# adj's rows of attention's second tile loaded into the idle ring while V is made

## The diff under test

adj's rows of tile 1 go to a buffer that lies over the four ring buffers, after the ring's last use in the stage before (ring_used at RING3), and not into prob1 after v_done. The scores of tile 1 read them there and write their results into prob1. ACT's first two writes of the ring in attention wait until all four of tile 1's scores have read it. The order of DVE's and ACT's instructions in the first step of attention changes too: three of tile 1's scores stand before the first step, its fourth stands behind the first two block transposes and ahead of the first ring_lo, and ACT makes tile 1's four exponentials before the ring's third and fourth parts.

```diff
+    adj_second = at("adj_second", [P, N], f32, REG_R)
...
             def adj_load(i, j):
-                sp.dma_start(prob[j][:, :], adj[ds(i * P, P), :]).then_inc(adj_in[j], 16)
+                place = adj_second if isinstance(i, int) and i == 1 else prob[j]
+                sp.dma_start(place[:, :], adj[ds(i * P, P), :]).then_inc(adj_in[j], 16)
...
             adj_load(0, 0)
+            sp.wait_ge(ring_used, RING3)
+            adj_load(1, 1)
+
             sp.wait_ge(v_done, NT)
-            adj_load(1, 1)
             blocks(0, 0)
...
             def p_hi(t, q):
                 act.wait_ge(pt_ready, NQ * t + q + 1)
+                if isinstance(t, int) and t == 0 and q < 2:
+
+                    act.wait_ge(s_ready, 2 * NQ)
                 act.wait_ge(ring_used, NQ * t + RING3 + q - 1)
...
-                if first_group and r == 0:
-                    p_hi(0, 2)
-                    exps(1, 1, range(0, 2))
-                    p_hi(0, 3)
-                    exps(1, 1, range(2, NQ))
-                    return
...
                 s = prob[j][:, n * D:(n + 1) * D]
-                nc.vector.scalar_tensor_tensor(s, Z[n][:, :], cbias[:, ds(t, 1)], s,
+                second = isinstance(t, int) and t == 1
+                if second and n == 0:
+
+                    dve.wait_ge(v_done, NT)
+                nc.vector.scalar_tensor_tensor(s, Z[n][:, :], cbias[:, ds(t, 1)],
+                                               adj_second[:, n * D:(n + 1) * D] if second else s,
                                                ALU.add, ALU.mult).then_inc(s_ready, 1)
...
-            for n in (0, 1):
+            for n in range(3):
                 score(1, 1, n)
...
                     p_blocks(0, 0, 0)
                     p_blocks(0, 1, 0)
-                    p_lo(0, 0)
-                    score(1, 1, 2)
-                    p_lo(0, 1)
-                    p_blocks(0, 2, 0)
                     score(1, 1, 3)
                     row_max(1, 1)
+                    p_lo(0, 0)
+                    p_blocks(0, 2, 0)
+                    p_lo(0, 1)
                     p_blocks(0, 3, 0)
                     row_sum(0, 0)
+                    score(2, 0, 0)
                     p_lo(0, 2)
-                    score(2, 0, 0)
+                    score(2, 0, 1)
                     p_lo(0, 3)
-                    score(2, 0, 1)
                     return
```

More of the change, by code:

```diff
@@ L779, in q_hi, with exps @@
                                          bias=qbias[:, a:a + 1]).then_inc(qt_hi, 1)
-            def exps(t, j, parts=range(NQ)):
+            def exps(t, j):
                 act.wait_ge(nmax_ready, t + 1)
-                for b in parts:
+                for b in range(NQ):
                     part = prob[j][:, b * D:(b + 1) * D]
```

## The program it belongs to

```python
h = relu(layernorm(x))                      # eps 1e-5
x = x + graph_convolution(h, adj)           # 2048 x 2048 matrices times h
h = relu(layernorm(x))
q = h @ W_q.T + b_q ; k = h @ W_k.T + b_k ; v = h @ W_v.T + b_v
z = (q @ k.T) / sqrt(512) * adj
z = where(z == 0, -10000, z)
x = x + relu(softmax(z, axis=1) @ v)
```

## Baseline

| what | before |
|---|---|
| median of 3 runs | 867.41 us (866.78 to 868.29) |
| profiled execution, its own time | 867.16 us |
| its span | 865.4 us |
| PE busy | 841.1 us (97%) |
| DVE busy | 543.7 us (63%) |
| ACT busy | 256.6 us (30%) |
| share of PE in the chain that ended last | 86% |
| DMA, in that chain | 4% |
| granted TensorE clock | 0.998 of full speed |

### One profiled run, no edit

The page is one execution under the profiler, slowest core; times in us unless marked ns, Lnnn a source line. Parts: engine busy times, 40 slices in busy tenths (PEclk is TensorE's granted clock), DMA queues, the critical chain, the costliest instruction groups (busy, mean ns, idle before and its releaser), DMA issues.

```text
span 865.4 us, 11383 instructions
## 1 busy us (share of the span) xinstructions
PE 841.1 (97%) x3834; PEld 707.4 (82%) x3834; DVE 543.7 (63%) x1025; ACT 256.6 (30%) x508; POOL 91.4 (11%) x63
## 2 busy tenths in 40 slices
PE   4899999999999999999999999999999999999998
PEld 3787888888888888888899977888888888888886
DVE  2885533345477888888555466666663666666674
ACT  1554422234232222222212122312233122312242
POOL 0675000000002222222200000000000000000000
PEclk9999999999999999999999999999999999999999
DMA  9960004000278989885210455515555455515571
GB/s 344 386 243 0 1 1 145 0 0 0 42 130 170 170 170 170 171 170 121 74 49 0 92 103 122 121 67 118 122 122 109 74 121 121 118 53 123 123 117 49
DMA packets 175044, 95.90 MB, mean 111 GB/s; under 512 B 136864, under 2 KB 144800, under 8 KB 172960
## 3 DMA queue, kind: packets, MB, share of 16 engines
q1 hardware_dynamic: 166368, 91.51, 46.4%
q10 hardware_dynamic: 8640, 3.94, 1.7%
HBM read 66.33 MB, written 8.39 MB: 86 GB/s over the span
## 4 chain that ended last, share of the span: by engine, by line
PE 86%; DMA 4%; DVE 3%; SPq 3%; POOL 1%; issue 1%; ACT 1%; ACTq 0%; DVEq 0%
PE bank L258 28%; PE bank L260 28%; PE bank L259 28%; SPq L269 3%; DMA P_blk<-prob 2%; DMA S<-in_adj 2%; DVE P_T L879 1%; POOL H L1331 1%; ACT prob L785 0%; DVE S L917 0%; DVE bn L900 0%; SPq L277 0%; PE bank L414 0%; DVE prob L1171 0%; PE bank L396 0%
## 5 line engine op out<-in xcount | busy, mean ns | idle before, releaser
L258 PE MATMUL bank<-V,ring_hi 128*128 128x512 f32 x256 | 100.0, 391 | 4.0 <-DVE ring_lo L884 4.0
L258 PE MATMUL bank<-G_hi,ring_hi 128*128 128x512 f32 x256 | 101.9, 398 | 0.4 <-DVE G_lo L944 0.4
L260 PE MATMUL bank<-G_hi,ring_lo 128*128 128x512 f32 x256 | 99.8, 390 | 0.0
L258 PE MATMUL bank<-U,ring_hi 128*128 128x512 f32 x256 | 99.7, 389 | 0.0
L259 PE MATMUL bank<-G_lo,ring_hi 128*128 128x512 f32 x256 | 99.7, 389 | 0.0
L259 PE MATMUL bank<-V,ring_hi 128*128 128x512 f32 x256 | 99.6, 389 | 0.0
L260 PE MATMUL bank<-HT,q_T 128*128 128x512 f32 x256 | 99.6, 389 | 0.0
L260 PE MATMUL bank<-V,ring_lo 128*128 128x512 f32 x256 | 99.6, 389 | 0.0
L258 PE MATMUL bank<-HT,q_T 128*128 128x512 f32 x256 | 99.6, 389 | 0.0
L259 PE MATMUL bank<-HT,q_T 128*128 128x512 f32 x256 | 99.6, 389 | 0.0
L260 PE MATMUL bank<-U,ring_lo 128*128 128x512 f32 x256 | 99.6, 389 | 0.0
(11 more groups left out here) (131 smaller groups left out, 1453.3 us busy)
## 6 DMA issues: line engine op xcount, KB each, us to landing
S<-in_adj SPq DMA_DIRECT2D x16, 1024.0 KB, 14.5
A_blk<-in_adj SPq DMA_DIRECT2D x64, 256.0 KB, 5.2
prob<-in_adj SPq DMA_DIRECT2D x16, 1024.0 KB, 4.8
P_blk<-prob SPq DMA_DIRECT2D x60, 256.0 KB, 6.9
H<-in_x SPq DMA_DIRECT2D x4, 1024.0 KB, 14.1
x_in<-in_x SPq DMA_DIRECT2D x16, 256.0 KB, 2.6
x_scratch<-x_out SPq DMA_DIRECT2D x16, 256.0 KB, 2.1
x_in<-x_scratch SPq DMA_DIRECT2D x16, 256.0 KB, 2.7
```

The lines of the kernel that those rows point to most:

```text
L258: nc.tensor.matmul(pe_out, hi_l, hi_r, start=first, stop=False)
L260: return nc.tensor.matmul(pe_out, lo_l, hi_r, start=False, stop=last)
```

## Timing with the edit

New time over old: 0.9941, so faster.

| | before | after |
|---|---|---|
| median | 867.51 us (6 runs, 866.78 to 869.95) | 862.41 us (6 runs, 862.21 to 862.55) |
| ratio to before | 1 | 0.9941 (95%: 0.9931 to 0.9951) |
| profiled execution, its span | 867.16 us, 865.4 us | 862.44 us, 860.6 us |

The kernel is 5.1 us faster.

The account below looks back on a forecast made before the run. The prediction took TensorE to bound the kernel, busy for 97% of the span. Stalls of 1.9 and 2.0 us sum to 3.9 us, less a few tenths 3.6 us, giving 863.8 us, between 863.0 and 866.0.

Parts of the forecast that it names:

- The first stall: TensorE's wait for ring_lo in tile 0's products with V; claimed to vanish with DVE's earlier scores and transposes, winning 1.9 us.
- The second stall: TensorE's wait for ring_lo in tile 1's products with V, 2.0 us; claimed covered, its chain coming 5.2 us sooner.
- The sum of 3.9 us: Both TensorE stalls at the start of attention, 1.9 us and 2.0 us, claimed as all that can be won.
- A few tenths off for thin margins and new waits: Deduction from the 3.9 us won at the start of attention, for thin margins and more waits, leaving 3.6 us.
- The base: The kernel before as the forecast read it: P_blk issued behind a 1 MB load at 487.3, transposed at 500.4.
- The way to the other side: In attention's first tiles, P_blk landing only at 499 to 500 makes new stalls of about 4 us: 867.6 us.

## Review

### Why the prediction was right in its causes and too small in its size

The main cause of the 5.1 us (863.8 us forecast, 862.41 measured): TensorE no longer stands still for a ring_lo in the first two tiles' products with V. Undisturbed matmuls start 0.227 us apart. Counting what their starts lie further apart than that, the kernel before lost 4.64 us there in its first profile, 5.38 and 4.60 in two more; the changed kernel lost none. TensorE's own work is the same (841.1 and 841.8 us busy).

- *The first stall goes because DVE's chain starts earlier.* Right, to 0.2 us. Forecast: scores at 489.7, 492.4 and 495.1, transposes until 499.2, first ring_lo until 501.9, third until 507.9. Measured: 489.8, 492.5, 495.3; 499.3; 502.0; 507.8. P_blk landed at 497.27, just behind the 495 to 497 of the forecast, which cost nothing, as DVE was busy until then. TensorE began the products at 503.2.
- *The second stall goes because P_blk is free sooner for tile 1.* Right. Its DMAs were issued at 505.0 and not at 510.1. With these DMAs alone held back to 509.7 a stall came back at that place, 4.2 us as worked out beforehand, and with the clock's part behind it the kernel took 868.3 us.
- *The sum of 3.9 us.* Here the prediction failed: the two stalls, put at 1.9 and 2.0 us, were mis-sized. It took the idle times of the wait table for the cost. They are counted from the modelled end of a matmul, 389 ns after its start, while undisturbed matmuls start 227 ns apart; and the first matmul after a stall took 0.34 us to the next start. By starts the two stalls and a small delay beside them were 4.64 us. Both distances could be read from the trace of the kernel before.
- *A few tenths off for thin margins and new waits, 3.6 us.* Also wrong: this term was 0.3 us and should have been nothing. The margin at the third ring_lo was about 0.9 us (ready at 507.8, wanted 24 matmuls or 5.4 us after 503.2), and no wait appeared.
- *The base.* The forecast started from one execution's trace. In the kernel before P_blk goes behind a 1 MB load and was transposed at 500.4, 501.3 and 499.9 in three profiles; the late one had 0.8 us more of gaps. That is part of the scatter of the kernel before, and it goes with the change as well. A gain of 4.6 us would have made the forecast 862.8 us, 5.1 was measured. The last 0.5 us is not taken apart: stalls that were longer in some executions than in the one read, and perhaps the clock (below).
- *The way to the other side, P_blk at 499 to 500 and new stalls.* It did not happen (497.3), but its mechanism is real: with P_blk held back to 500.7 in the changed kernel the time was 866.2 us.

Which part of the change does it? With the new order alone and the load in its old place the time was 866.6 us, so the early load carries 4.2 of the 5.1 us; in the one profile of that kernel 2.7 us of this are extra distances between matmuls. With the load early but P_blk of tile 0 as late as before it was 866.2 us, nearly the same loss (2.5 us of stall, and 1.7 us of lower clock behind it in the profile). So what counts in the early load is that P_blk's DMAs stand first in the queue when V is done; early scores without it win little, 0.5 us by the medians and 0.3 us by the distances between matmuls. ACT's order is needed too: with the third ring part ahead of the exponentials again, P_blk of tile 1 came 3 us later and the kernel took 865.2 us. These losses overlap and do not add up. The opposite half was not tried: P_blk first and adj's rows behind it. Nor could the early load run with DVE's old order, where the first ring_lo stands ahead of scores that still read the ring's place.

Not settled is why the median with the new order alone lies 1.2 us above that kernel's profiled execution. Its seven executions of lower mean clock (0.994) were the long ones. With P_blk of tile 0 late, a profile of that mean clock shows a stall of 2.3 us and the clock at half speed behind it, for 1.7 us more; but none of the seven has a profile. The same holds for the kernel before: 17 of its 31 executions have a mean clock of 0.993 or 0.994 and a median 0.4 us above the others, and the changed kernel's six have none so low. So the change may also have spared the kernel falls of the clock behind its two stalls. Three profiles of the kernel before, at 0.996 and 0.998, show none, and the mean clock alone does not prove one: it also varies with a stretch at half speed near the kernel's start, 3.4 us long in two of the three and 6.8 us in the third.

### What to carry to other kernels

Size a stall of a pipelined engine by the distance between starts, less the undisturbed distance, not by the idle column; here that made 4.6 us of 3.9. When a load moves away from a busy moment, ask first what stands behind it in its queue: the reader of the load won little, the DMAs behind it won the time. And where two waits form one chain through a single buffer (here P_blk), shift the chain on paper, event by event; that gave each stall in these experiments within 0.5 us.

### What the runs showed of the hardware

- After TensorE had waited 2.3 us and 4.0 us for a ring_lo, its granted clock was 0.54 and 0.55 of full speed in the mean of the next 3.6 us, nearly all of it at 1.2 of 2.4 GHz, and nine matmuls came about 0.43 us apart. Each time that cost 1.7 us more than the stall. After waits of 1.8 to 2.2 us in the other profiles (eight stalls) it did not fall; whether it does in executions without a profile is open.
- P_blk's four DMAs (1 MB from one place in SBUF to another) took 10.1 to 10.4 us in the first two tiles from their first issue to the last landing with no load right ahead of them, 12.7 to 13.8 us behind the load of 1 MB from HBM.
